# Cross attention: eight heads' queries prepared ahead, the other queries turned inside the attention loop and passed through DRAM

## The chip, the cores and the metric

The kernel runs on one core of a Trainium2 chip. That core has five engines with queues of their own: PE (matrix products and transposes, with weight loads beside them), DVE (vector work), ACT (scalar functions and copies), POOL (a second, slower vector engine that also issues DMAs) and SP (here it issues DMAs alone). An engine works through its queue in order; where an instruction waits for a semaphore, everything behind it on that engine waits too. The metric is the device time of one execution in microseconds. Before the change it is 1894.9 us, the median of three runs (1891.81 to 1895.22).

## The reference

There are 16 batches of 64 tokens with 512 features, and for each batch a context of 1601 keys with 128 features. Three blocks follow each other, each added to its input; the change concerns the first alone:

```
xq = layernorm(x)          -> 32 heads of 16 features
xk = xv = ctx              ->  8 key heads of 16 features; 4 query heads share one
scores = xq . xk / sqrt(16) + mask
x = x + softmax(scores) . xv
x = x + latent_attention(layernorm(x))
x = x + ffn(layernorm(x))
```

Everything is in float32. The scores' product is done on PE in bf16: a query or key is split into three bf16 terms (the rounded value, the rounded rest, and the rest of that), and six products of terms are summed. Six terms of 16 features make a column of 96 rows, so that one product over 96 rows gives the score.

## The kernel before

*Units.* The cross attention has 128 units, one for each batch and key head. A unit has 256 query rows (4 query heads of 64 tokens), in two halves of 128, against 1601 keys. 887 of the 1891.5 us of the span belong to this phase; latent attention and the feed-forward block follow and are not touched.

*Ahead of the loop* (L1127 to L1288) all queries are prepared. X lies in eight tiles of 128 rows (two batches each). DVE takes the layer norm's statistics of all tiles (L1205 to L1218), normalizes a tile (L1232), and DVE, ACT and POOL make its six stacked terms in `q_stack`. PE transposes them (L1285, 32 transposes a tile) into four PSUM buffers `qtp`, and ACT (L1257) and DVE (L1223) copy them to `q_stackT`, 96 rows that stay in SBUF for the whole phase. Meanwhile POOL splits the keys of batch 0 into terms (`split`, L1074 to L1084) and writes them to DRAM (`kparts`, L1089); SP loads values, then the first three units' keys and queries.

*The loop* is written as a step for each unit on each engine, and the engines run at different distances from each other:

- SP's step (i): if i is even, the values of units i-4 and i-3 (`load_v`, L1123, which waits until the products of the two units before them are done), then three key loads (L1113) and a query load (L1117) into the slot that unit i-3 left, then, if i is even, the store of the outputs of an older pair (L1368).
- PE's step (i): scores of the first half (`qk`, L1416); the turning of earlier units (`turn`); scores of the second half; in odd steps the products with the values of two units (`pv`, L1451 and L1456), in even steps the rest of the turning of unit i-1 and the turning back of an output pair (`back`, L1465).
- Turning: a unit's shifted scores are transposed in seven chunks into `tring`, a ring of three PSUM banks: chunks 0 to 2 of the first half, chunk 3 the 65 remaining keys of both halves (the tail, L1431), chunks 4 to 6 of the second half (L1437). A chunk may go into its bank when ACT has read the chunk three before it. The tail's chunk needs only the first half of its bank.
- DVE adds the mask and finds the maxima (L1517), and sums and divides the outputs (L1524, L1527); POOL subtracts the maximum (`move`, L1329), splits the next batch's keys and adds finished outputs to X (L1335); ACT does the exponentials (L1569), takes an output pair (L1574) and norms it (L1580).

SBUF holds three slots of keys and queries, two of values, four of shifted scores. Steps 0 to 7 stand ahead of a hardware loop of six units each.

Of the kernel before, what the change touches and what calls it, by code (L numbers as in the profile page):

```python
# [23 lines left out]
NTERM = len(TERM_Q)  # L24
STACK = NTERM * HD

# [32 lines left out]
FIRST_STEPS = 8  # L59

# [16 lines left out]
def build(nc, a, out):  # L77
    xattn = nc.dram_tensor("xattn_scratch", (NI, P, 2 * HD), F32).ap()
    kparts = nc.dram_tensor("kparts_scratch", (BATCH, 3, P, CTX_LEN), BF16).ap()
    qc_d = nc.dram_tensor("qc_scratch", (AH * AHD, TOK), F32).ap()  # L80
    kc_d = nc.dram_tensor("kc_scratch", (AH * AHD, TOK), F32).ap()

    with ExitStack() as top:
# [6 lines left out]
        phase_cross_attention(nc, a["x"], a["ctx_kT"], a["ctx_v"], a["mask"], X, ident, kparts, xattn, ln)  # L90
# [954 lines left out]
def phase_cross_attention(nc, x, ctx_k, ctx_v, mask, X, ident, kparts, xattn, ln):  # L1045
    with ExitStack() as c:
# [9 lines left out]
        identb = sb("identb", [P, P], BF16)  # L1056
        bn, mv, var, std, rstd, newt = (ln[name] for name in ("bn", "mv", "var", "std", "rstd", "newt"))
        q_stackT = sb("q_stackT", [STACK, BATCH, HEADS, SEQ], BF16)
# [7 lines left out]
        def split(pool, carrier, b, part):  # L1066
# [3 lines left out]
            if part == 0:  # L1070
                wait_count(pool, k_stored, 48 * b)
                pool.wait_ge(k_in, 16 * b + 16)
                carry_wait(pool, carrier)
                g.tensor_copy(kpart[0][:], kfull[:]).then_inc(k_split, 1)  # L1074
            elif part == 3:
                pool.wait_ge(k_split, K_PARTS * b + 3)
                carry_wait(pool, carrier)
                g.tensor_copy(kpart[1][:], kfull[:]).then_inc(k_split, 1)
            elif part < 3:
                pool.wait_ge(k_split, K_PARTS * b + 1)  # L1080
                g.tensor_tensor(kfull[:, half], kfull[:, half], kpart[0][:, half], ALU.subtract).then_inc(k_split, 1)
            else:
                pool.wait_ge(k_split, K_PARTS * b + 4)
# [3 lines left out]
        def store_part(pool, b, q):  # L1087
            pool.wait_ge(k_split, K_PARTS * b + (1, 4, 6)[q])
            pool.dma_start(kparts[bass.ds(b, 1), q].rearrange("o p t -> (o p) t"), kpart[q][:]).then_inc(k_stored, 16)  # L1089
# [11 lines left out]
        qcols = q_stackT[:].rearrange("p b h s -> p (b h s)")  # L1101
        kp = kparts.rearrange("b q (g d) t -> b g q d t", d=HD)

        def load(sp, b, g, j, first, parts_in=None):

            i = b * KV_HEADS + g
            if parts_in is not None:
                sp.wait_ge(*parts_in)
            if not first:
                sp.wait_ge(max_ready, 2 * (i - SLOTS) + 2)  # L1110
            row = 0
            for nq in (3, 2, 1):
                sp.dma_start(kslot[j][row:row + nq * HD, 0:CTX_LEN],  # L1113
                             kp[bass.ds(b, 1), bass.ds(g, 1), 0:nq].rearrange("o u q d t -> (o u q) d t"),
                             ).then_inc(slot_loaded[j], 16)
                row += nq * HD
            sp.dma_start(qslot[j][:].rearrange("p a n -> p (a n)"),  # L1117
                         qcols[:, bass.ds(i * 2 * P, 2 * P)]).then_inc(slot_loaded[j], 16)
# [7 lines left out]

        with ExitStack() as c1:  # L1127
# [533 lines left out]
```

## Time and profile before

| | us |
|---|---|
| median of three runs | 1894.9 (1891.81 to 1895.22) |
| the profiled execution | 1893.0 |
| its span | 1891.5 |
| ahead of the first scores | 52.46 |
| cross attention, end | 887 |
| latent attention and feed-forward | 1004.5 |

| engine | busy in the span | in the attention loop, of 834.60 us |
|---|---|---|
| PE | 1808.4 (96%) | 807.21 |
| DVE | 1275.7 (67%) | 508.41 |
| ACT | 852.9 (45%) | 534.01 |
| POOL | 677.8 (36%) | 598.46 |

The second column is an average over three phases with different limits; the third is the stage that the change touches. A row of a timeline gives the start, the duration, the engine, the line and the operation, and in brackets the idle time ahead of it with what ended it; SPq rows are DMA issues, and their duration is that of issuing. How long the transfer takes to land stands in the view of DMA issues.

### The profile page before, as it was taken

What the parts mean: (1) busy time and instruction counts of PE and PEld (TensorE: products, weight loads), DVE (VectorE), ACT (ScalarE), POOL (GpSimd) and SP (SyncE); (2) the same over time, 40 slices, a digit from 0 to 9 for tenths busy, and PEclk for the clock granted to TensorE, in tenths of its full rate; (3) what the DMA queues carried; (4) which work ended last, traced back from release to release, by engine and by line L of the source; (5) the groups of instructions that cost most, each with busy time, mean ns of one, the idle gap of its engine ahead of it and who ended that gap; (6) DMA issues with size and microseconds to landing.
All of it is one profiled execution on the core that took longest, in us unless ns stands there. A gap on an engine that the chain in (4) does not pass through costs nothing. (4 is left out here: it accounts for less than half of the span.)

```text
span 1891.5 us, 46679 instructions
## 1 busy us (share of the span) xinstructions
PE 1808.4 (96%) x16732; PEld 1159.9 (61%) x16732; DVE 1275.7 (67%) x2142; ACT 852.9 (45%) x1827; POOL 677.8 (36%) x702
## 2 busy tenths in 40 slices
PE   3799999999999999998999999999999999999998
PEld 3577677677667667765465565565556556544545
DVE  8566666665665666666377777777777775599875
ACT  5466666666666666665333333333333333221111
POOL 4677777777777777753000000000000000000000
PEclk9899999999999999999999999999999999999999
DMA  4233434444434433332311111111111111000000
GB/s 150 84 108 113 124 112 125 119 118 117 123 120 122 122 115 113 112 89 66 139 41 36 33 39 37 33 37 37 33 33 40 36 28 35 1 1 6 12 11 17
DMA packets 110403, 134.20 MB, mean 71 GB/s; under 512 B 47184, under 2 KB 79824, under 8 KB 110352
## 3 DMA queue, kind: packets, MB, share of 16 engines
q1 hardware_dynamic: 104208, 100.77, 18.9%
q0 software_dynamic: 6144, 32.79, 5.0%
q8 instruction: 27, 0.44, 0.1%
q14 instruction: 24, 0.20, 0.0%
HBM read 99.16 MB, written 28.06 MB: 67 GB/s over the span
## 5 line engine op out<-in xcount | busy, mean ns | idle before, releaser
L1517 DVE CUSTOM_DVE_ANT_0 shift<-scores,maskrow 128x1601 f32<-128x1601 f32 x256 | 467.7, 1827 | 316.8 <-PE scores L1416 316.8
L1569 ACT ACTIVATE probsT<-tring 128x512 f32<-128x512 f32 (+1 forms) x896 | 444.4, 571 | 152.8 <-PE tring L1437 136.1
L1329 POOL TENSOR_SCALAR shift<-shift,negmax 128x1601 f32<-128x1601 f32 x256 | 411.0, 1609 | 202.2 <-DVE negmax L1517 198.5
L522 PE MATMUL rope_ps<-xT,wslot 128*128 128x512 f32 x1024 | 467.8, 600 | 1.5 <-DVE out_ps L621 1.5
L1437 PE MATMUL tring<-ident,shift 128*128 128x128 f32 x3072 | 393.9, 278 | 10.9 <-POOL shift L1329 8.3
L1437 PEld LDWEIGHTS tring<-ident,shift 128*128 128x128 f32 x3072 | 335.1, 142 | 49.4 <-ACT probsT L1569 14.2
L522 PEld LDWEIGHTS rope_ps<-xT,wslot 128*128 128x128 f32 x1024 | 185.0, 190 | 201.2 <-issue 198.8
L503 POOL COPY vpair<-vnat 64x32 f32 (+1 forms) x256 | 53.0, 207 | 672.0 <-PE out_ps L558 626.3
L1416 PE MATMUL scores<-kslot,qslot 96*128 96x512 bf16 (+1 forms) x1024 | 218.3, 335 | 13.5 <-DVE negmax L1517 7.6
L642 DVE COPY qb<-rope_ps 64x512 f32<-64x512 f32 x128 | 88.9, 695 | 146.0 <-PE rope_ps L522 143.3
L1451 PE MATMUL opsum<-probsT,vslot 128*17 128x256 f32 x3072 | 185.6, 380 | 0.6 <-issue 0.6
L722 ACT ACTIVATE aprobs<-aprobs 128x512 f32<-128x512 f32 x128 | 80.6, 630 | 229.4 <-DVE aprobs L652 229.4
L717 ACT COPY qa<-rope_ps 64x512 f32<-64x512 f32 x128 | 74.0, 578 | 229.9 <-PE rope_ps L522 229.9
L1416 PEld LDWEIGHTS scores<-kslot,qslot 96*128 96x128 bf16 x1024 | 88.1, 97 | 98.0 <-DVE negmax L1517 20.6
L1451 PEld LDWEIGHTS opsum<-probsT,vslot 128*17 128x17 f32 x3072 | 79.3, 97 | 66.5 <-issue 15.8
L998 PE MATMUL up_ps<-wT,rowT 128*128 128x512 f32 (+1 forms) x256 | 103.1, 549 | 5.5 <-ACT rowT L945 5.5
L1574 ACT COPY outT<-opsum 128x512 f32<-128x512 f32 x64 | 37.5, 585 | 145.8 <-PE opsum L1456 145.8
L1010 PE MATMUL down_ps<-wT,hT 128*128 128x512 f32 (+1 forms) x252 | 97.7, 546 | 1.4 <-ACT hT L945 1.4
L652 DVE TENSOR_TENSOR aprobs<-score_ps,rmax 128x512 f32<-128x512 f32 x128 | 88.5, 692 | 5.8
L647 DVE TENSOR_REDUCE rmax<-score_ps 128x8 f32<-128x512 f32 x128 | 87.3, 682 | 5.4 <-PE score_ps L539 5.4
L539 PE MATMUL score_ps<-ka,qa 68*64 68x64 f32 x2048 | 84.6, 225 | 0.0
L548 PEld LDWEIGHTS tr_ps<-ident,aprobs 128*128 128x128 f32 x512 | 61.9, 141 | 34.2 <-issue 33.7
(163 smaller groups left out, 1960.8 us busy)
## 6 DMA issues: line engine op xcount, KB each, us to landing
kparts_scratch<-kpart POOLq DMA_DIRECT2D x48, 400.2 KB, 4.7
kslot<-kparts_scratch SPq DMA_DIRECT2D x128, 150.1 KB
wslot<-in_wq_rope SPq DMA_DIRECT2D x64, 256.0 KB, 2.6
vslot<-in_ctx_v SPq DMA_DIRECT2D x128, 110.5 KB, 2.2
kfull<-in_ctx_kT POOLq DMA_DIRECT2D x16, 800.5 KB, 8.3
kslot<-kparts_scratch SPq DMA_DIRECT2D x128, 100.1 KB
kslot<-kparts_scratch SPq DMA_DIRECT2D x128, 50.0 KB
qslot<-q_stackT SPq DMA_DIRECT2D x128, 48.0 KB
```

The lines of the kernel that those rows point to most:

```text
L522: last = nc.tensor.matmul(rope_ps[half][:], wslot[s][:, ch, :], xT[:, ch, half * 512:(half + 1) * 512], start=(ch == 0), stop=(ch == DC - 1))
L642: v.tensor_copy(q_rows[1][s][ROPE:, half * 512:(half + 1) * 512], rope_ps[half][ROPE:, :]).then_inc(rope_dve[half], 1)
L647: v.tensor_reduce(rmax[h][:], score_ps[h][:], AX_X, ALU.max).then_inc(max_ready[h], 1)
L652: v.tensor_tensor(probs[h][:], score_ps[h][:], rmax[h][:].rearrange("p (a o) -> p a o", o=1).to_broadcast([P, PAIRS, SEQ]), ALU.subtract). ...
L998: last = nc.tensor.matmul(up_ps[g][:, 0:hi - lo], rowT[:, i % 2, ch, :], wT[:, lo // P:hi // P, ch * P:(ch + 1) * P], start=(ch == 0), sto ...
L1010: last = nc.tensor.matmul(down_ps[(i + k) % 2][:, cols], hT[:, ch, :], w1T[:, ch, cols.start // P:cols.stop // P, :], start=(ch == 0), sto ...
L1329: g.tensor_scalar(shift[j][:, 0:CTX_LEN], shift[j][:, 0:CTX_LEN], -1.0, negmax[:, j:j + 1], ALU.mult, ALU.add).then_inc(moved, 1)
L1416: last = nc.tensor.matmul(sc_flat[:, lo:hi], qslot[s][:, h, :], kslot[s][:, lo:hi], start=True, stop=True)
L1437: last = nc.tensor.transpose(tring[:, ring_at(k + 1, chunk), q * P:(q + 1) * P], shift[(2 * k + h) % 4][:, at:at + P], ident[:])
L1451: nc.tensor.matmul(opsum[at:at + HD + 1, lo:lo + 2 * P], vslot[s][:, tile, :], pt[:, tile, :], start=(tile < COL_TILES), stop=False)
L1517: v.tensor_tensor_reduce(out=shift[j][:, 0:CTX_LEN], in0=sc_flat[:, 0:CTX_LEN], in1=maskrow[:], scale=-1.0, scalar=3.0e38, op0=ALU.add, op ...
L1569: a.activation(dst, src, ACT.Exp).then_inc(exped, 1)
```

## The change

Ahead of the loop only tile 0 (batches 0 and 1) is loaded and normalized. Its first eight heads (two key heads, "task 0") are stacked, transposed and copied as before, to a `q_stackT` that now holds only these. The other three quarters of tile 0 (tasks 1 to 3) are split into three terms, transposed as three terms (not six) into PSUM, and copied to `firstT`. The key split of batch 0 moves from POOL to casts on ACT and subtractions on DVE, by halves; unit 0's keys are copied from the parts in SBUF straight into the slot, and POOL writes the parts to DRAM for the others. The tiles 1 to 7 of X are loaded after that, and their statistics are taken by DVE in steps 2 to 4 of the loop.

All queries but task 0 go through a DRAM buffer `qparts` with 96 rows for each tile, head and token: six DMAs (one for each row block of the stack) write the three terms, each as often as the stack has it (`store_terms`). The query load of a unit then reads 96 rows of 4 heads of 64 tokens, with a piece of 128 bytes for each row and head where it was 512 bytes.

The remaining 28 tasks (n = 4 to 31, eight heads of a tile each) run in the loop, one for each pair of units, between units 6 and 61. DVE normalizes (`norm_queries`, step 2n-4), ACT and POOL alternate in making the terms (`first_terms`, `rest`, `second_terms`, `last_term`, step 2n-3), PE transposes three terms into the second half of the tail's ring bank (step 2n-2, ahead of the tail), ACT copies them from there to `turnedT`, of which there is one, and SP writes `turnedT` out (step 2n+2). The copy waits until the stores of the tasks before it have landed; PE's chunk 6, the next that goes into that bank, waits for the copy. The hardware loop is written twice, with tasks for units 8 to 61 and without for the rest.

```diff
+            def take_queries(n, k):
+                act.wait_ge(q_turned, n - QUARTERS + 1)
+                wait_count(act, q_stored, 16 * NTERM * (n - QUARTERS))
+                a.copy(turnedT[:].rearrange("p a n -> p (a n)"), q_turn(k)).then_inc(q_evac, 1)
...
+        def task_at(i):
+            return i // 2 + 1 if 2 * QUARTERS - 2 <= i <= 2 * TASKS - 4 and i % 2 == 0 else None
+        def q_turn(k):
+            return tring[:, ring_at(k, TAIL), 2 * P:4 * P].bitcast(BF16)[:, 0:TERMS * P]
...
+        def store_terms(sp, src, n, stored):
+            t, q = divmod(n, QUARTERS)
+            for row, term in enumerate(TERM_Q):
+                sp.dma_start(qparts[t, row * HD:(row + 1) * HD, 2 * REP * q:2 * REP * (q + 1), :],
+                             src[:, term, :]).then_inc(stored, 16)
+        def store_queries(sp, n):
+            sp.wait_ge(q_evac, n - QUARTERS + 1)
+            store_terms(sp, turnedT, n, q_stored)
...
             def step(i):
                 b, g = divmod(i, KV_HEADS)
                 if i % 2 == 0 and i >= 6:
                     load_v(sp, i - 4, 0, False)
                     load_v(sp, i - 3, 1, False)
-                load(sp, b, g, i % SLOTS, False, (k_stored, 48 * b + 48))
+                load(sp, b, g, i % SLOTS, False)
                 if i % 2 == 0 and i >= 8:
                     store((i - 8) // 2)
                 if b % 2 == 1 and b > 1 and g == 0:
                     load_x(b // 2 - 1)
+                task = task_at(i - 4)
+                if task is not None:
+                    store_queries(sp, task)
+            sp.wait_ge(mask_in, 32)
+            load(sp, 0, 1, 1, True)
+            for j in range(2):
+                load_v(sp, j, j, True)
+            for group, (lo, hi) in enumerate(x_groups):
+                sp.dma_start(X[:, lo:hi], x_tiles[lo:hi].rearrange("t p d -> p t d")).then_inc(x_in[group], 16)
+            for n in range(1, QUARTERS):
+                store_terms(sp, firstT[:, n - 1], n, first_q_stored[n - 1])
+                if n == 1:
+                    load(sp, 0, 2, 2, True)
...
-            def turn(i, k, chunks):
+            def turn(i, k, chunks, task=None):
                 for chunk in chunks:
...
                     wait_count(pe, exped, CHUNKS * i + chunk - RING + 1)
+                    if task is not None and chunk == TAIL:
+                        pe.wait_ge(q_ready, task - QUARTERS + 1)
+                        for term in range(TERMS):
+                            last = nc.tensor.transpose(q_turn(k + 1)[:, term * P:(term + 1) * P], q_terms[:, term, :],
+                                                       identb[:])
+                        last.then_inc(q_turned, 1)
+                    if task is not None and chunk == TAIL + RING:
+                        pe.wait_ge(q_evac, task - QUARTERS + 1)
...
+            def norm_queries(n):
+                wait_count(dve, q_ready, n - QUARTERS)
+                carry_wait(dve, carrier)
+                x_n = X[:].rearrange("p t d -> p (t d)")[:, bass.ds(n * P, P)].rearrange("p (h d) -> p d h", d=HD)
+                v.tensor_scalar(q_norm[:].rearrange("p (d h) -> p d h", d=HD), x_n, q_mean[:, bass.ds(n, 1)], q_rstd[:, bass.ds(n, 1)],
+                                ALU.subtract, ALU.mult).then_inc(q_normed, 1)
...
+            def rest(n):
+                pool.wait_ge(q_first, n - QUARTERS + 1)
+                g.tensor_tensor(q_rest[:], q_norm[:], q_terms[:, 0, :], ALU.subtract).then_inc(q_rested, 1)
+            def last_term(n):
+                pool.wait_ge(q_second, n - QUARTERS + 1)
+                g.tensor_tensor(q_terms[:, 2, :], q_rest[:], q_terms[:, 1, :], ALU.subtract).then_inc(q_ready, 1)
```

SP's queue before, an even step in the attention loop, from its value loads to the output's store:

```order
L1123 DMA vslot<-in_ctx_v 128x221 [waits pv_done] x2
L1113 DMA kslot<-kparts_scratch 48x1x1601 [waits max_ready,k_stored]
L1113 DMA kslot<-kparts_scratch 32x1x1601
L1113 DMA kslot<-kparts_scratch 16x1601
L1117 DMA qslot<-q_stackT 96x256
L1368 DMA xattn_scratch<-outslot 128x2x32 [waits o_done]
```

SP's queue after, the same step; `turnedT` is the one buffer of turned queries, `q_evac` counts ACT's copies into it:

```order
L1163 DMA vslot<-in_ctx_v 128x221 [waits pv_done] x2
L1117 DMA kslot<-kparts_scratch 48x1x1601 [waits max_ready,k_stored]
L1117 DMA kslot<-kparts_scratch 32x1x1601
L1117 DMA kslot<-kparts_scratch 16x1601
L1132 DMA qslot<-qparts_scratch 96x4x64 [waits first_q_stored1]
L1450 DMA xattn_scratch<-outslot 128x2x32 [waits o_done]
L1139 DMA qparts_scratch<-turnedT 16x8x128 [waits q_evac]
L1139 DMA qparts_scratch<-turnedT 16x8x128 x5
```

Six stores now stand at the end of the step, behind the seven DMAs that were there; the query load has another source.

ACT's queue after, in an even step, at the exponentials of the second half (before, these follow each other with nothing between them):

```order
L1727 ACTIVATE probsT<-tring 65x256 [waits t_ready]
L70 ISA [waits q_turned]
L1737 COPY turnedT<-tring 128x384 [waits q_stored]
L1717 REGISTER_ALU
L1727 ACTIVATE probsT<-tring 128x4x128 [waits t_ready]
```

and before:

```order
L1569 ACTIVATE probsT<-tring 65x256 [waits t_ready]
L1559 REGISTER_ALU
L1569 ACTIVATE probsT<-tring 128x4x128 [waits t_ready]
L1559 REGISTER_ALU
L1569 ACTIVATE probsT<-tring 128x4x128 [waits t_ready]
```

The copy stands between the tail's exponential and that of chunk 4; what is behind it on ACT waits with it.

PE's queue before, in an even step, from the scores of the second half to the turning back:

```order
L1416 MATMUL scores<-kslot,qslot 128x65
L1431 MATMUL tring<-ident,shift 65x128 [waits exped,moved]
L1431 MATMUL tring<-ident,shift 65x128
L1437 MATMUL tring<-ident,shift 128x128 [waits exped]
L1437 MATMUL tring<-ident,shift 128x128 x3
L1437 MATMUL tring<-ident,shift 128x128 [waits exped]
L1437 MATMUL tring<-ident,shift 128x128 x3
L1437 MATMUL tring<-ident,shift 128x128 [waits exped]
L1437 MATMUL tring<-ident,shift 128x128 x3
L1465 MATMUL opsum<-ident,outT 128x128 [waits outT_ready]
```

and after:

```order
L1513 MATMUL scores<-kslot,qslot 128x65
L1528 MATMUL tring<-identb,q_terms 128x128 [waits q_terms_ready,exped,moved]
L1528 MATMUL tring<-identb,q_terms 128x128 x2
L1536 MATMUL tring<-ident,shift 65x128 x2
L1542 MATMUL tring<-ident,shift 128x128 [waits exped]
L1542 MATMUL tring<-ident,shift 128x128 x3
L1542 MATMUL tring<-ident,shift 128x128 [waits exped]
L1542 MATMUL tring<-ident,shift 128x128 x3
L1542 MATMUL tring<-ident,shift 128x128 [waits q_evac,exped]
L1542 MATMUL tring<-ident,shift 128x128 x3
L1570 MATMUL opsum<-ident,outT 128x128 [waits outT_ready]
```

Three transposes of query terms are new ahead of the tail, and the last chunk's first transpose waits for `q_evac` as well.

## Rows read from the trace of the kernel before

**Rows 1.** Windows: us, PE, PEld, DVE, ACT, POOL busy, PE clock, DMA share, GB/s
```profile
52.40:887.00 834.60, 807.21 (x8704) 578.96 (x8704) 508.41 (x656) 534.01 (x1218) 598.46 (x412) 0.99 0.38 111
```

**Rows 2.** Timeline of the start: start us, us, engine line operation [idle before <-releaser]
```profile
4.46 1.29 DVE L1205 BATCH_NORM_STATS2 bn<-X 128x6 f32<-128x512 f32 x2 [4.46 <-DMA X<-in_x]
...
20.86 0.55 DVE L1232 TENSOR_SCALAR xq<-X,mv,rstd 128x512 f32<-128x512 f32 x1
...
52.46 0.85 PE L1416 MATMUL scores<-kslot,qslot 96*128 96x512 bf16 x4 [1.82 <-DVE opsum L1508]
```

**Rows 3.** Groups of instructions, 0 to 52.4 us: busy us, mean ns | idle
```profile
L1285 PE MATMUL qtp<-identb,q_stack 128*96 128x128 bf16 x256 | 17.1, 229 | 33.6 <-DVE q_stack L1243 23.9 <-ACT q_stackT L1257 9.7
...
L1239 DVE TENSOR_TENSOR xr<-xq,q_stack 128x512 f32<-128x512 f32 x8 | 5.5, 693 | 0.3
...
L1217 DVE TENSOR_TENSOR rstd<-rstd,newt 128x8 f32<-128x8 f32 x1 | 3.8, 3827 | 0.0
...
L1216 DVE TENSOR_SCALAR newt<-newt 128x8 f32<-128x8 f32 x1 | 0.2, 171 | 0.0
```

**Rows 4.** Timeline of one pair of units, an even and an odd step
```profile
311.97 0.85 PE L1416 MATMUL scores<-kslot,qslot 96*128 96x512 bf16 x4
312.10 0.82 SPq L1123 DMA_DIRECT2D vslot<-in_ctx_v  x2
...
312.65 2.46 PE L1437 MATMUL tring<-ident,shift 128*128 128x128 f32 x20
...
313.01 1.94 SPq L1113 DMA_DIRECT2D kslot<-kparts_scratch  x3
...
315.63 0.41 PE L1431 MATMUL tring<-ident,shift 128*65 128x128 f32 x2
315.64 0.58 SPq L1368 DMA_DIRECT2D xattn_scratch<-outslot  x1
...
315.88 1.47 PE L1437 MATMUL tring<-ident,shift 128*128 128x128 f32 x12
...
316.08 2.01 ACT L1569 ACTIVATE probsT<-tring 65x256 f32<-65x256 f32 x4 [0.20 <-PE tring L1431]
...
317.86 0.55 PEld L1416 LDWEIGHTS scores<-kslot,qslot 96*128 96x128 bf16 x4 [0.30 <-DVE negmax L1517]
...
324.57 0.85 PE L1416 MATMUL scores<-kslot,qslot 96*128 96x512 bf16 x4
```

**Rows 5.** DMA issues: counts, KB, us to landing; last two: the output's store
```profile
kfull<-in_ctx_kT POOLq DMA_DIRECT2D x16, 800.5 KB, 8.3
vslot<-in_ctx_v SPq DMA_DIRECT2D x128, 110.5 KB, 2.2
L1368 SPq DMA_DIRECT2D xattn_scratch<-outslot x64: 359/582/1727, 98.3 to 885.9; - x64
DMA to landing us min/median/max: 1.6/5.1/6.3
```

**Rows 6.** Groups of instructions, 100 to 870 us, ACT's output copy
```profile
L1574 ACT COPY outT<-opsum 128x512 f32<-128x512 f32 x60 | 35.1, 585 | 136.2 <-PE opsum L1456 136.2
```

**Rows 7.** Windows around an idle PE at the loop's start, and the turning there
```profile
65.50:67.50 2.00, 0.16 (x1) 0.13 (x2) 1.69 (x2) 0.00 (x0) 0.12 (x1) 1.00 0.08 30
67.50:69.50 2.00, 2.00 (x10) 1.55 (x9) 0.84 (x1) 0.14 (x1) 2.00 (x2) 0.57 0.09 11
69.50:71.00 1.50, 1.50 (x9) 1.50 (x8) 0.99 (x2) 1.06 (x2) 1.50 (x2) 0.50 0.38 118
...
68.23 3.82 PE L1437 MATMUL tring<-ident,shift 128*128 128x128 f32 x20
```

**Rows 8.** PE's waits, 52 to 880 us: total us, times, longest us
```profile
PE tring L1437 <- POOL shift L1329: 8.3, 14, 0.7
```

**Rows 9.** Groups of instructions, 100 to 870 us, POOL's key subtractions
```profile
L1084 POOL TENSOR_TENSOR kpart<-kfull,kpart 128x800 bf16<-128x800 f32 x14 | 23.9, 1711 | 0.0
```

**Rows 10.** One line's instructions in a later phase: ns least/median/most, first and last start
```profile
L308 DVE TENSOR_SCALAR xn<-X,mv,rstd x8: 528/546/1302, 889.3 to 898.4; 128x512 f32<-128x512 f32 x8
```

More of the change, by code:

```diff
@@ L24 @@
 NTERM = len(TERM_Q)
+TERMS = 3
 STACK = NTERM * HD
@@ new lines, in _ @@
+                act.wait_ge(var_ready, 1)
+                nc.scalar.activation(std[:, 0:1], var[:, 0:1], ACT.Sqrt).then_inc(std_ready, 1)
+                cast(0, 0)
+                act.wait_ge(xq_ready, 1)
+                nc.scalar.copy(by_column(late[:, 0, :]), late_rows(xq[:, P:])).then_inc(late_high, 1)
+                cast(0, 1)
+                act.wait_ge(q1_ready, 1)
+                for term in (1, 2):
+                    nc.scalar.copy(q_stack[:, :, term, :], q_stack[:, :, 0, :]).then_inc(copy_act, 1)
@@ L1466, in back, with step @@
                 last.then_inc(back_ready, 1)
-            def step(i, k, loads, pair, first=0, last=NI):
+            def step(i, k, loads, pair, first=0, last=NI, task=None):
                 def known(unit):
@@ L1527, in output, with step @@
                 v.reciprocal(rinv[:], osum[:, :, HD]).then_inc(rinv_ready, 1)
-            def step(i, k, pair, score=True):
+            def step(i, k, pair, score=True, task=None, ahead=False):
                 if score:
                     add_max(i, k, 0)
+                if ahead:
+                    query_stats(k, 0)
                 if k % 2 == 1 and k >= 5:
@@ new lines, in _ @@
+            for i in range(head):
+                step(i, i, (i - 5) // 2, task=task_at(i + 2), ahead=True)
+            for loops in (range(TASK_LOOPS), range(TASK_LOOPS, (NI - FIRST_STEPS) // STEP_UNITS)):
+                with dve.Fori(loops.start, loops.stop) as m:
+                    for k in range(head, head + STEP_UNITS):
+                        task = task_at(k + 2) if loops.start == 0 else None
+                        step(STEP_UNITS * m + k, k, STEP_UNITS // 2 * m + (k - 5) // 2,
+                             task=None if task is None else 3 * m + task)
@@ L1581, in norm, with first_terms, second_terms, step @@
                                  scale=rinv[:, h:h + 1]).then_inc(o_done, 1)
-            def step(i, k, pair, reused, first=0, last=NI):
+            def first_terms(n):
+                act.wait_ge(q_normed, n - QUARTERS + 1)
+                a.copy(q_terms[:, 0, :], q_norm[:]).then_inc(q_first, 1)
+            def second_terms(n):
+                act.wait_ge(q_rested, n - QUARTERS + 1)
+                a.copy(q_terms[:, 1, :], q_rest[:]).then_inc(q_second, 1)
+            def step(i, k, pair, reused, first=0, last=NI, task=None):
                 def known(unit):
@@ L1594, in step @@
                     if known(k - 1):
-                        for chunk in range(CHUNKS):
+                        for chunk in range(TAIL):
+                            exp(i - 1, k - 1, chunk)
+                    if known(k - 1):
+                        exp(i - 1, k - 1, TAIL)
+                    if task is not None:
+                        take_queries(task, k)
+                    if known(k - 1):
+                        for chunk in range(TAIL + 1, CHUNKS):
                             exp(i - 1, k - 1, chunk)
                 else:
+                    if task is not None:
+                        first_terms(task)
                     if known(k - 1):
```

407 lines of the change are left out of this document (242 added, 165 removed).

## The prediction

> **What bounds the kernel now.** I read the page's busy shares and slices first, then the stretches by stage, then the timeline of the start and of one pair of units, and last the DMA issues. From 52.40 to 887 us PE is busy 807.21 of 834.60 us (97%), with a granted clock of 0.99 [rows 1]: the attention loop is bound by PE, and whatever makes PE stand still inside it is paid in full.
>
> The start is a chain of the whole query preparation: statistics from 4.46 us, normalizing at 20.86, and scores only at 52.46 [rows 2]. Between lie 256 transposes into PSUM, 17.1 us busy in all (0.067 each) with 33.6 us of waiting for DVE and ACT [rows 3]. A start that prepares less can give part of this back.
>
> In the loop one pair of units takes 324.57 - 311.97 = 12.60 us [rows 4]. I call the start of the even step S (311.97 here). SP starts the two value loads of that step at S+0.13, as they wait until the products of the step before are done; then come three key loads (to S+2.98), the query load and the output's store (S+3.67 to S+4.25). Each issue takes about 0.6 us. PE begins the last turning of the step at S+3.66 (tail chunk), and the three full chunks behind it at S+3.91, 1.47 us in all: the third of them, chunk 6, at S+3.91+0.98 = S+4.89. At the end of the step PE's weights wait 0.30 us for DVE's maximum: that is all the slack there is.
>
> **The change, part by part.** *Start.* Seven of eight tiles leave the block ahead of the loop, and the key split goes from POOL to ACT and DVE. One X tile instead of two has to land: between 3.5 us (my choice) and the 4.46 of now [rows 2]. Statistics (0.65) and nine small operations follow, which can take 0.17 each, but of which one took 3.83 us [rows 3]; the key subtractions that POOL ran then are gone, so I take 0.2 each. With 0.55 for the normalizing the first query rows exist at about 7 us. The key chain is the longer one. 800 KB of keys took 8.3 us to land [rows 5]; in two halves, issued by SP behind a smaller X, I take 7.5 for the first use. Then, by halves, come casts on ACT and four subtractions of 800 columns on DVE. 512 columns took 693 ns on DVE [rows 3], 800 take 1.08; with casts of 0.8 between, the last part is there at 13.5 to 14.5. One issue (0.65) and a landing like the value load's 2.2 [rows 5] make 17.0, and the block's end 17.5. Bounds: 15, if the halves overlap fully, and 21, if keys land only after 8.3 us of transfer and small operations stay slow. First scores go from 52.46 to 17.5: **-35.0** (-37.5 to -31.5).
>
> *First units.* Behind the start SP issues some 30 DMAs (12 loads, 18 stores of first queries) at 0.65 = 19.5 us before unit 3's keys, with landing 39; unit 3 is wanted at 17.5 + 3 x 6.3 = 36.4. That costs about 2.5. DVE gets statistics of seven tiles and a chain of small operations in steps 2 to 4, ACT a table load: 2 more. **+4.5** (0, if all of it lies beside PE, to 9).
>
> *Tasks.* 28 tasks run in units 6 to 61. Each puts a normalizing step on DVE, two casts and a copy on ACT, two subtractions on POOL, three bf16 transposes on PE (0.067 each, 0.2) and six DMAs on SP. PE's chunk 6 needs the ring bank whose free half holds the transposed queries, so it now waits for ACT's copy of them; ACT's copy waits until the *task before's* six stores have landed, since there is one buffer for them. Those six stand in SP's step two units later, whose first instruction waits for the products of the unit before. That is SP's step which runs at the same time as the PE step in which the copy stands [rows 4]: the stores come behind seven DMAs, from S+4.25 on. So the copy doesn't meet a store issued one pair earlier; it meets one that has not been issued yet.
>
> Six issues at 0.58 + 0.05 [rows 4]: the last starts at S+4.30 + 5 x 0.63 = S+7.45. Its landing is not in the trace; the nearest rows are the output's store, also SBUF to DRAM from SP, which took 1.6, 5.1 and 6.3 us (least, median, most), and the value load with 2.2 [rows 5]. I take 2.5, as the store of 32 KB in 128 pieces is plain and the median of 5.1 belongs to rows whose pieces are 64 bytes long: landed at S+9.95. ACT's copy, 128x384 beside a 128x512 copy of 585 ns [rows 6], takes 0.48; 0.2 for the way to PE as in the row of ACT's first exponential [rows 4]. Chunk 6 starts at S+10.63 instead of S+4.89: 5.74, less the slack of 0.30, **5.45**. Bounds of this wait: issues at 0.36 each (the least) and landing in 1.6 give S+8.15 and 3.6; landing in 5.1 gives S+12.55 and 8.05. ACT's exponentials of chunks 4 and 5 stand behind the copy on its queue, and PE's next unit needs them; they need 1.0 us, in which PE turns chunk 6, turns back and computes scores, so I add nothing.
>
> The Trainium skill, page "DMA: Bandwidth & Descriptors", section "Anatomy of one DMA — SWDGE (gpsimd) path", gives a transfer some 2.0 us fixed, most of it the receipt of the write, plus its bytes over 436 GB/s. For 32 KB that is an estimate of 2.1 us, 0.4 less than I take, 27 x 0.4 = 11 us less in all; the trace's store rows at 1.6 to 6.3 [rows 5] hold it.
>
> Then the clock. Before, PE stood from 65.5 to 67.5 (0.16 us busy); in the 2.0 us after that its granted clock was 0.57 and in the next 1.5 us 0.50, that is 1.2 GHz, and 20 transposes took 3.82 us [rows 7] where the pair above has 2.46 [rows 4]. A stall of over 5 us in each pair should do this each time: 1.36 by the transposes, 2.0 x 0.43 + 1.5 x 0.5 = 1.6 by the windows, 0 if it doesn't fall. I take **1.25**.
>
> So 6.7 a task. Task 4 waits for no store; tasks 5 to 31 do: 27 x 6.7 = **+181**. In these stretches POOL is never late, so half of its present 8.3 us of stalls [rows 8] goes: **-4**. The other work of a task (DVE's, POOL's two subtractions at about 0.4, from 1711 ns for 800 columns [rows 9]) lies inside the stall and costs nothing there. After unit 61 the loop is as it was, except that queries come from DRAM in 128-byte pieces, a load that is issued three units ahead.
>
> Sum against the profiled execution (1893.0; the runs' median is 1.9 above): 1893.0 - 35.0 + 4.5 + 181 - 4 = 2039.5, **2040**.
>
> **Rivals.** *B, a short wait.* Stores issue at 0.36 and land in 1.6, and the clock hardly falls: 27 x 3.75 = 101, 1959.5. For it: the least values of the rows; against: 64 issues with a median of 0.58 [rows 5]. *C, slow landing.* The six stores share the engines with three key loads and land like the output's: 8.05 + 1.6 = 9.65, x 27 = 261, 2119. For it is the median of 5.1, against it the value load's 2.2.
>
> *D, the other side: faster.* The copy finds the stores landed, because SP runs a step ahead of where I put it. From what point: if the last store lands before S+4.2, that is, if the stores are issued in the PE step before. Then a task costs 0.2 on PE (27 x 0.2 = 5.4), and POOL's eight subtractions a batch (3.4), half of them late, 7 x 1.7 = 12: 1893 - 35 + 4.5 + 17 = 1879.5. Against it: the value loads at S+0.13 stand ahead of them in each pair [rows 4].
>
> *E, the port.* As D, but DVE's normalizing is held by POOL. In a later phase the same kind of operation took up to 1302 ns against a median of 546 [rows 10], which I put down to POOL's work beside it. In two of four tasks of a batch two splits of 1711 ns stand back to back on POOL [rows 9]; if the normalizing waits 3.1 each, 7 x 6.3 = 44: 1923.5. The Trainium skill, "SBUF — State Buffer", section "Who interferes with whom", says the shared pair is an exclusive lock and the loser waits for the whole instruction. The stretched row fits that, and in my forecast such a wait is hidden behind the stores.
>
> **How the numbers follow.** Forecast 0.73; B 0.08; C 0.09; D 0.06; E 0.03; the rest (0.01) lies between D and E. D is the only faster one: 0.06. Within 0.2%, about what a measurement of this kernel can tell from no change, there is 0.02, from E or a mild wait with a good start; slower 0.92. The forecast's own range, from the bounds of landing, issue and clock, goes from 27 x 4.3 to 27 x 8.8 about the rest: 1975 to 2096. To reach part of C I take 1975 to 2105.
>
> **What would show it.** ACT's copy of the turned queries idle for about 5 us before it in each pair of units 8 to 61, ended by the store's DMA; PE idle before its chunk 6, ended by that copy; a pair of about 19.3 us there and 12.6 after; granted clock dips in each of these pairs; first scores at 17.5; attention's end at about 887 + 147 = 1034; latent attention and the rest unchanged. It is wrong if the pairs with a task stay under 13.5 us, or if what ends PE's wait is DVE or POOL.

## The result, and the profile after

The changed kernel takes 2092.89 us (median of four runs, 2090.61 to 2098.57) beside 1894.33 us for the one before: 1.1055 times the time, with a 95% interval of 1.103 to 1.108. It is slower by 198.6 us, where 145 us had been forecast; the time lies in the range of 1975 to 2105.

The page of the profiled execution (2093.0 us, span 2091.4) shows the loss without any working: engines, then the granted clock in 40 slices.

```profile
span 2091.4 us, 46797 instructions
PE 1856.6 (89%) x16577; PEld 1196.8 (57%) x16577; DVE 1282.1 (61%) x2141; ACT 863.9 (41%) x1884; POOL 684.4 (33%) x747
...
PEclk9988888788879999999999999999999999999999
```

PE's share fell from 96% to 89%, and the clock is at 7 or 8 tenths in slices 3 to 12, that is from about 105 to 630 us. Two stretches of the changed kernel, the pairs of units with tasks 5 to 31 and what follows of the attention (columns as in [rows 1]):

```profile
88.60:654.30 565.70, 399.18 (x3758) 292.59 (x3753) 239.81 (x296) 252.48 (x592) 281.43 (x235) 0.83 0.31 83
654.30:1089.00 434.70, 422.49 (x4601) 302.67 (x4594) 265.67 (x349) 282.64 (x647) 301.34 (x206) 1.00 0.39 107
```

The same units in the kernel before:

```profile
107.40:453.10 345.70, 338.26 (x3678) 242.75 (x3672) 212.34 (x270) 224.35 (x513) 260.71 (x182) 1.00 0.41 120
453.10:887.00 433.90, 421.71 (x4602) 302.94 (x4594) 265.67 (x349) 282.61 (x647) 301.10 (x206) 1.00 0.37 107
```

The 27 pairs take 565.7 us instead of 345.7: +220.0, or 8.15 each. PE's idle time in them is 166.5 instead of 7.4 (+159.1, 5.89 a pair), its busy time +60.9 (2.26 a pair). Behind them the two kernels run alike. The whole account, from the starts of PE's scores: first scores at 22.07 instead of 52.46 [rows 2], -30.4; units 0 to 7 in 66.5 instead of 54.9 us, +11.6; the 27 pairs, +220.0; the other pairs, +0.7; latent attention and the rest, -2.0. The sum is +199.9, as the spans have it.

What PE and ACT wait for, 15 to 1090 us (us in total, times, longest):

```profile
PE tring L1542 <- ACT turnedT L1737: 165.6, 27, 9.6
PE scores L1513 <- DMA qslot<-qparts_scratch: 8.6, 2, 5.9
...
PE tring L1542 <- POOL shift L1388: 4.1, 7, 0.7
PE scores L1513 <- DMA qslot<-q_stackT: 3.2, 1, 3.2
...
ACT turnedT L1737 <- DMA qparts_scratch<-turnedT: 161.1, 27, 9.4
```

Twenty-seven waits of PE for ACT's copy, and twenty-seven of that copy for the stores of the task before it. POOL's 14 waits [rows 8] are 7. One pair in the timeline, to be laid beside [rows 4]; S is 380.52 here:

```profile
380.52 0.85 PE L1513 MATMUL scores<-kslot,qslot 96*128 96x512 bf16 x4
380.65 0.83 SPq L1163 DMA_DIRECT2D vslot<-in_ctx_v  x2
...
383.99 0.68 SPq L1450 DMA_DIRECT2D xattn_scratch<-outslot  x1
...
384.71 3.80 SPq L1139 DMA_DIRECT2D qparts_scratch<-turnedT  x6
...
391.45 0.48 ACT L1737 COPY turnedT<-tring 128x384 bf16<-128x384 bf16 x1 [6.29 <-DMA qparts_scratch<-turnedT]
...
392.08 1.09 PE L1542 MATMUL tring<-ident,shift 128*128 128x128 f32 x4 [6.46 <-ACT turnedT L1737]
...
401.60 0.85 PE L1513 MATMUL scores<-kslot,qslot 96*128 96x512 bf16 x4
```

SP reaches the stores at S+4.2, behind its other seven DMAs; the copy runs at S+10.9; chunk 6 starts at S+11.6 instead of S+4.9, and its four transposes take 1.09 us. The clock around it (windows of the same pair):

```profile
385.60:392.05 6.45, 0.02 (x1) 0.01 (x1) 4.22 (x3) 0.60 (x2) 4.32 (x4) 0.77 0.56 152
392.05:394.00 1.95, 1.92 (x9) 1.85 (x10) 0.00 (x0) 1.65 (x4) 0.00 (x0) 0.50 0.93 309
394.00:396.00 2.00, 2.00 (x10) 1.21 (x8) 0.48 (x1) 0.00 (x0) 0.00 (x0) 0.53 0.53 130
396.00:398.00 2.00, 1.95 (x17) 1.55 (x16) 1.88 (x4) 1.75 (x4) 0.44 (x1) 1.00 0.13 48
```

PE works for almost four microseconds at half its clock (1.2 GHz) before 2.4 GHz come back.

### The profile page after: what moved, and what is told of

The parts are those of the page before. It is cut to its first block and busy times, and to the rows that moved or that the text cites. A ratio compares the mean times of both kernels' runs of the same rounds, so it can differ in the third digit from the quotient of the medians.

```text
span 2091.4 us, 46797 instructions
## 1 busy us (share of the span) xinstructions
PE 1856.6 (89%) x16577; PEld 1196.8 (57%) x16577; DVE 1282.1 (61%) x2141; ACT 863.9 (41%) x1884; POOL 684.4 (33%) x747
## 5 line engine op out<-in xcount | busy, mean ns | idle before, releaser
L1542 PE MATMUL tring<-ident,shift 128*128 128x128 f32 x3072 | 431.0, 292 | 173.9 <-ACT turnedT L1737 165.6
L1727 ACT ACTIVATE probsT<-tring 128x512 f32<-128x512 f32 (+1 forms) x896 | 449.5, 571 | 200.0 <-PE tring L1542 179.4
L1542 PEld LDWEIGHTS tring<-ident,shift 128*128 128x128 f32 x3072 | 363.0, 151 | 222.2 <-issue 185.7
L1513 PE MATMUL scores<-kslot,qslot 96*128 96x512 bf16 (+1 forms) x1024 | 238.6, 359 | 24.2 <-DMA qslot<-qparts_scratch 8.6
L647 DVE COPY qb<-rope_ps 64x512 f32<-64x512 f32 x128 | 88.9, 695 | 145.0 <-PE rope_ps L527 142.9
L1513 PEld LDWEIGHTS scores<-kslot,qslot 96*128 96x128 bf16 x1024 | 96.8, 104 | 113.9 <-issue 17.7
L1556 PEld LDWEIGHTS opsum<-probsT,vslot 128*17 128x17 f32 x3072 | 79.4, 97 | 66.5 <-issue 15.8
L544 PE MATMUL score_ps<-kb,qb 128*64 128x64 f32 x2048 | 81.5, 222 | 0.0
```

The costliest lines, as they stand in the source:

```text
L544: last = nc.tensor.matmul(score_ps[h][rows, b // 2, :], q_rows[h][s][:, tok], k_rows[h][s][:, tok], start=True, stop=True)
L647: v.tensor_copy(q_rows[1][s][ROPE:, half * 512:(half + 1) * 512], rope_ps[half][ROPE:, :]).then_inc(rope_dve[half], 1)
L1513: last = nc.tensor.matmul(sc_flat[:, lo:hi], qslot[s][:, h, :], kslot[s][:, lo:hi], start=True, stop=True)
L1542: last = nc.tensor.transpose(tring[:, ring_at(k + 1, chunk), q * P:(q + 1) * P], shift[(2 * k + h) % 4][:, at:at + P], ident[:])
L1556: nc.tensor.matmul(opsum[at:at + HD + 1, lo:lo + 2 * P], vslot[s][:, tile, :], pt[:, tile, :], start=(tile < COL_TILES), stop=False)
L1727: a.activation(dst, src, ACT.Exp).then_inc(exped, 1)
```

## The experiments

**1. The stores one pair earlier.** One number, which places a task's six stores in SP's queue:

```diff
-                task = task_at(i - 4)
+                task = task_at(i - 2)
```

> The six stores of a task stand one pair earlier in SP's queue (SP's step 2n instead of 2n+2), all else as in the changed kernel. Theory (the copy waits because the stores of the task before are issued in the very PE step in which it wants the buffer): the stores are issued about 5 to 10 us after the start of the even step S of their own task and land before S+12.6, so the next copy finds them landed; ACT's wait for them falls from 161 us to under 5, a pair with a task takes about 12.6 + 0.33 (three transposes) = 12.9, clock 1.00, total 2092.9 - 27 x 7.8 = about 1882. Rival 1 (the stores land slowly because they share the DMA engines with key loads and 128-byte query pieces): 1 to 4 us of wait are left in each pair, 1930 to 2000. Rival 2 (the tasks' work on DVE and POOL costs in itself, for instance the 3.54 us that DVE's normalizing takes beside POOL's subtractions): the store wait goes, but pairs stay at 14 or more, total above 1915.

Measured: 1904.9 us (1.0062 of before, 1.0039 to 1.0085). The changed kernel's loss of 198 us falls to 12. The copy waits for nothing any more; one line's instructions, with an empty list of what it waited for:

```profile
L1737 ACT COPY turnedT<-tring x28: 464/464/465, 80.6 to 454.6; 128x384 bf16<-128x384 bf16 x28
```

So the theory holds for the wait, and rival 1 falls: the stores land in time although they share the DMA engines with everything that they shared them with before. But the total is 23 us above the expectation. Of the 27 pairs 15 take 12.8 us, the others 13.7 to 18.4; together they last 374.8 us, 29.1 more than before. Part of rival 2 is in there. One of the late pairs:

```profile
270.19 3.18 POOL L1388 TENSOR_SCALAR shift<-shift,negmax 128x1601 f32<-128x1601 f32 x2
...
270.93 4.02 DVE L1686 TENSOR_SCALAR q_norm<-X,q_mean,q_rstd 128x128 f32 x1
...
273.32 1.51 POOL L1086 CAST kpart<-kfull 128x1601 bf16<-128x1601 f32 x1
...
274.98 0.30 ACT L1748 CAST q_terms<-q_norm 128x128 bf16<-128x128 f32 x1 [3.34 <-DVE q_norm L1686]
...
275.83 0.43 PE L1536 MATMUL tring<-ident,shift 128*65 128x128 f32 x2 [2.38 <-ACT probsT L1727]
```

DVE's normalizing, 0.385 us at the median, lasts 4.02 us here: it ends at 274.95, when POOL's three instructions (two shifts and a cast, back to back until 274.83) are through. ACT's cast waits for it and holds the exponentials, PE waits for those, 2.38 us. The Trainium skill, "SBUF — State Buffer", section "Who interferes with whom", says that a DVE operation which takes the shared port pair and a GpSimd instruction exclude each other for the whole instruction, and names tensor_scalar among the operations that can. The trace agrees: 4.02 against 0.385 us.

**2. Three buffers instead of one.** SP's order is left as in the changed kernel:

```diff
-        turnedT = sb("turnedT", [P, TERMS, P], BF16)
+        turnedT = [sb(f"turnedT{i}", [P, TERMS, P], BF16) for i in range(3)]
...
-                wait_count(act, q_stored, 16 * NTERM * (n - QUARTERS))
+                act.wait_ge(q_stored[t % 3], 16 * NTERM * (m + (t - 1) // 3))
```

> Three buffers for the turned queries instead of one, each with a semaphore of its own; SP's queue is left in the changed kernel's order. Theory (one buffer and its stores' place together make the wait): the copy now waits for the stores of three tasks before, long landed, so total as in the run with earlier stores, about 1882 (within 5 us). Rival 1 (slow landing): also no wait, so this run alone does not tell; together with the other it does: this one at 1882 and the other at 1930 or more. Rival 2 (work on DVE and POOL): above 1915 in both.

Measured: 1905.88 us (1.0058, 1.0035 to 1.0081), the same as experiment 1, and as far above the expected 1882. Either remedy is enough: it takes the late stores *and* the single buffer to make the wait.

**3. The stores ahead of the key loads.**

```diff
                     load_v(sp, i - 3, 1, False)
+                task = task_at(i - 4)
+                if task is not None:
+                    store_queries(sp, task)
                 load(sp, b, g, i % SLOTS, False)
...
-                task = task_at(i - 4)
-                if task is not None:
-                    store_queries(sp, task)
```

> The six stores stay in SP's step 2n+2 but stand directly behind the two value loads, ahead of the key loads, the query load and the output's store. Theory: the first starts at S+1.0, the last at S+4.2 and lands at S+6.6, so ACT's wait falls from 6.0 to about 1.9 us a task and PE's idle time to about 2.0; a pair takes 12.6 + 0.33 + 2.0 = 14.9 if the clock holds and 16.8 if it falls for as long as after the long wait; total 1935 to 1990. Rival 1 (slow landing because of shared DMA engines): the stores now run ahead of the loads, the wait goes nearly to zero and the pair to 13: 1885. Rival 2 (work on DVE and POOL): little changes in what is left, pairs of 17 or more.

Measured: 1944.52 us (1.0262, 1.0237 to 1.0287), in the theory's range. A pair from its timeline (S is 301.29), with the windows behind the wait:

```profile
302.30 3.80 SPq L1139 DMA_DIRECT2D qparts_scratch<-turnedT  x6
...
307.46 0.48 ACT L1736 COPY turnedT<-tring 128x384 bf16<-128x384 bf16 x1 [1.53 <-DMA qparts_scratch<-turnedT]
...
308.08 0.63 PE L1541 MATMUL tring<-ident,shift 128*128 128x128 f32 x4 [1.70 <-ACT turnedT L1736]
```

```profile
307.00:309.00 2.00, 0.92 (x9) 0.93 (x10) 2.00 (x3) 1.54 (x4) 1.95 (x3) 1.00 0.67 186
309.00:311.00 2.00, 2.00 (x18) 1.57 (x15) 2.00 (x2) 0.80 (x3) 2.00 (x2) 1.00 0.44 107
```

The wait follows the place in SP's queue: the stores begin at S+1.0 instead of S+4.2, the last of six also lands sooner (1.9 us at the median instead of 2.5), and PE's wait falls from 6.46 to 1.70 us. Two thirds of the pairs take 14.2 to 14.6 us, the theory's case with the clock held: the windows have 1.00. The others take up to 17.6, with queries that now land late behind the stores (PE waits for these 22.3 us in nine places, start included). So a wait of 1.7 us in each pair costs its own length here, and one of 6 us costs 2 us more than its length.

**4. PE kept busy in the wait.**

```diff
                     if task is not None and chunk == TAIL + RING:
+                        pe.wait_ge(max_ready, 2 * i + 4)
+                        for _ in range(36):
+                            nc.tensor.transpose(sc_flat[:, 0:P], ident[:], ident[:])
                         pe.wait_ge(q_evac, task - QUARTERS + 1)
```

> The changed kernel with 36 transposes of the identity added on PE in front of its wait for the copy, into the scores' bank (their result is used by nothing); they take 4.5 to 5 us at full clock, so the wait for the copy stays nearly as it is while PE is not idle. Theory (some 1.9 us of the 8.15 us that a task costs are the granted clock, which falls to 0.5 behind the idle time): the clock stays at 1.00, a pair takes 21.1 - 1.9 = 19.2, total 2092.9 - 27 x 1.9 = about 2042. Rival 3 (the 1.9 us are ACT's exponentials that queue up behind the copy, and the later start of the next pair's maxima): pair and total as in the changed kernel, 2085 to 2100, or longer if the transposes stick out.

Measured: 2052.9 us (1.0834, 1.0808 to 1.0860), 40 us less with more work. A pair of 17.8 us:

```profile
346.64 4.15 PE L1534 MATMUL scores<-ident 128*128 128x128 f32 x36 [0.80 <-DVE negmax L1626]
350.42 0.48 ACT L1740 COPY turnedT<-tring 128x384 bf16<-128x384 bf16 x1 [5.03 <-DMA qparts_scratch<-turnedT]
350.95 0.66 PE L1545 MATMUL tring<-ident,shift 128*128 128x128 f32 x4 [0.16 <-ACT turnedT L1740]
```

```profile
351.00:354.00 3.00, 3.00 (x25) 2.58 (x26) 1.11 (x1) 2.33 (x6) 0.36 (x1) 1.00 0.62 195
```

The copy still waits for the stores for 161.2 us over all, but chunk 6 runs in 0.66 us instead of 1.09 and the clock stays at 1.00. Rival 3 falls: that part of the loss is the clock. The 27 pairs give back 51.7 us (514.0 instead of 565.7, from the starts of PE's scores), as the theory has it (27 x 1.9); the transposes end at 350.8 while the copy is through at 350.9, so they do not stick out here. Only the three pairs with SP's loads of finished outputs (see 8) still take 23.9 to 24.5 us, since their wait is up to 4.6 us longer than the 36 transposes. That the total misses the expected 2042 by 11 us comes from outside these pairs: units 0 to 7 last 7.6 us longer, 4.7 of it in the step of task 4, which has no wait to fill, and the phases behind the attention, which the edit does not touch, last 4.9 us longer in this profile.

**5. The second batch's keys loaded later** (on top of experiment 1).

```diff
                 store_first(2)
-                load_ctx(pool, 1)
...
             every = range(KV_HEADS)
+            load_ctx(pool, 1)
```

> The version with earlier stores (1904.9), and POOL's load of the second batch's keys (800 KB) moved from the block ahead of the loop to the first thing POOL does in the loop. Theory (the block's end at 21.9 instead of 17.5 us is this load: it shares the DMA engines with unit 0's last key rows, and the block ends with it): first scores at 18 instead of 21.5, total about 1901. Rival (the start is bound by the chain of casts, subtractions and the landing of the key rows themselves): first scores stay at 20.5 to 21.5, total within 1.5 of 1904.9.

In the changed kernel the end of the start looks like this (timeline):

```profile
13.46 1.34 SPq L1206 DMA_DIRECT2D kslot<-kpart  x1
13.62 0.54 POOL L1100 DMA_DIRECT2D kfull<-in_ctx_kT  x1
...
22.04 0.14 PEld L1513 LDWEIGHTS scores<-kslot,qslot 96*128 96x128 bf16 x2 [7.99 <-DMA kslot<-kpart]
22.07 1.50 PE L1513 MATMUL scores<-kslot,qslot 96*128 96x512 bf16 x4 [7.75 <-PEq L1170]
```

and with the edit like this:

```profile
13.88 0.61 SPq L1206 DMA_DIRECT2D kslot<-kpart  x1
...
17.68 0.14 PEld L1513 LDWEIGHTS scores<-kslot,qslot 96*128 96x128 bf16 x2 [3.39 <-DMA kslot<-kpart]
17.71 1.50 PE L1513 MATMUL scores<-kslot,qslot 96*128 96x512 bf16 x4 [3.15 <-PEq L1170]
18.05 0.54 POOL L1100 DMA_DIRECT2D kfull<-in_ctx_kT  x1 [4.19 <-DMA kslot<-kpart]
```

First scores stand at 17.71 instead of the 21.5 of experiment 1. PE's first weights wait for the last key rows until 22.04 in the changed kernel, 8.6 us behind their issue at 13.46, and until 17.68 with the edit, 3.8 behind 13.88: the theory's mechanism is right, 800 KB of a later batch held up the first. But the run takes 1902.32 us (1.0043, 1.0029 to 1.0057), which cannot be told from 1904.9: the fifth pair of units (unit 8) starts at 88.8 us against 88.9. The gain is given back within the first units, which wait for their own loads instead (6.2 us for unit 1's).

**6. SP's queue at the start reordered** (on top of 5): task 1's stores and unit 2's loads ahead of X, the other first stores behind units 3 and 5.

```diff
             load(sp, 0, 1, 1, True)
+            store_terms(sp, firstT[:, 0], 1, first_q_stored[0])
             for j in range(2):
                 load_v(sp, j, j, True)
+            load(sp, 0, 2, 2, True)
...
-            for n in range(1, QUARTERS):
-                store_terms(sp, firstT[:, n - 1], n, first_q_stored[n - 1])
-                if n == 1:
-                    load(sp, 0, 2, 2, True)
             for i in range(SLOTS, NI):
                 step(i)
+                if i in (3, 5):
+                    n = (i + 1) // 2
+                    store_terms(sp, firstT[:, n - 1], n, first_q_stored[n - 1])
```

> The run before, and SP's queue at the start reordered: unit 1's loads, task 1's six stores, the value loads, unit 2's loads, then X; the twelve stores of tasks 2 and 3 behind the loads of units 3 and 5. Theory (units 0 to 7 take 67 us where they took 55 before, because units 1 and 2 wait 3.8 and 5.9 us for queries that stand behind X's 1.75 MB and the stores): the 5.9 us wait falls to about 2, units 0 to 7 take 60 to 63, total 4 to 7 below the run before: about 1895. Rival (these units are slow because the whole transfer volume, DVE's statistics or the clock bound them): units 0 to 7 stay at 65 to 68, total as the run before.

Measured: 1894.97 us (1.0017, 1.0006 to 1.0029), 7.4 below the run before it. Units 0 to 7 take 62.0 us instead of 71.1, and unit 8 starts at 80.5. The order of SP's queue held these units, by 9 us; now experiment 5's gain arrives too. They still take 7.1 us more than the 54.9 before.

**7. The normalizing on ACT** (on top of 1 alone).

```diff
-                v.tensor_scalar(q_norm[:].rearrange("p (d h) -> p d h", d=HD), x_n, q_mean[:, bass.ds(n, 1)], q_rstd[:, bass.ds(n, 1)],
-                                ALU.subtract, ALU.mult).then_inc(q_normed, 1)
...
+                a.activation(q_norm[:].rearrange("p (d h) -> p d h", d=HD), x_n, ACT.Identity,
+                             bias=q_mean[:, bass.ds(n, 1)], scale=q_rstd[:, bass.ds(n, 1)]).then_inc(q_normed, 1)
```

> The version with earlier stores (1904.9), with the queries' normalizing moved from DVE to ACT (an activation with scale and bias; the bias, minus mean times rstd, is made once). Theory (what is left of the tasks' cost, 1.08 us a pair beside the former 12.6 to 13.4, is mostly DVE's normalizing of 0.38 us that lasts 2.6 to 4.0 us while POOL's instructions run, which holds DVE's next maximum, ACT's casts and PE's tail chunk): pairs of 14 to 17 us with a task go, what is left is 0.33 a pair and POOL's waits, total 1904.9 - 12 to 18 = 1887 to 1893. Rival (the left-over is from queries that land late in 128-byte pieces and from POOL's own subtractions): total 1900 to 1905.

Measured: 1900.25 us (1.0045, 1.0029 to 1.0060), 4.7 less, a third of what was expected. It lies at the fast end of the rival's range, and its interval overlaps that of experiment 1 (1.0039 to 1.0085): the gain in the total is hardly clear of noise. The operation itself is steady now, ACT's against DVE's of experiment 1 (ns least, median, most):

```profile
L1744 ACT ACTIVATE q_norm<-X,q_mean,q_rstd x28: 603/620/627, 67.7 to 436.8; 128x128 f32 x27, 128x128 f32<-128x128 f32 x1
```

```profile
L1686 DVE TENSOR_SCALAR q_norm<-X,q_mean,q_rstd x28: 382/385/4034, 69.1 to 443.0; 128x128 f32 x27, 128x128 f32<-128x128 f32 x1
```

The 27 pairs take 367.7 us instead of 374.8. The waits for ACT's exponentials at the tail are gone, those for POOL's shifting stay, and three waits for queries of 2 to 4.2 us with the slow clock behind them remain.

**8. All together, and SP's loads of outputs one step later.** The edits of 5, 6 and 7 on top of 1:

> Earlier stores, the later load of keys, the reordered start of SP's queue and the normalizing on ACT together. Theory: the gains add: 1904.9 - 3.5 - 6 - 15 = about 1880, faster than the kernel before by 0.6%. Rival (a common bound, the DMA engines, lies under all three): less than half of the sum, 1892 or more.

Measured: 1889.96 us (0.9983, 0.9972 to 0.9994). 14.9 us of the expected 24.5 came, more than half, so no common bound: the measured gains, 9.9 by experiments 5 and 6 together and 4.7 by 7, add up to 14.6. What was left stood out in the timeline, once in each two batches:

```profile
397.95 5.19 SPq L1462 DMA_DIRECT2D xa_slot<-xattn_scratch  x3
...
403.18 3.84 SPq L1139 DMA_DIRECT2D qparts_scratch<-turnedT  x6
407.12 1.99 SPq L1117 DMA_DIRECT2D kslot<-kparts_scratch  x3
...
409.16 0.41 SPq L1132 DMA_DIRECT2D qslot<-qparts_scratch  x1
...
415.17 1.09 PE L1514 MATMUL scores<-kslot,qslot 96*128 96x512 bf16 x4 [3.48 <-DMA qslot<-qparts_scratch]
```

SP issues for nine microseconds, and the next unit's keys and queries come behind that. So the loads of outputs were moved by one step, away from the stores:

```diff
-                if b % 2 == 1 and b > 1 and g == 0:
+                if b % 2 == 1 and b > 1 and g == 1:
                     load_x(b // 2 - 1)
```

> The run with all four edits (1890.0), and SP's loads of finished outputs (four DMAs, 4.5 us of issuing, once in two batches) moved one step later, from the even step that also issues a task's six stores to the odd step behind it. Theory (in three pairs SP issues the four loads and the six stores, 8.3 us, ahead of the next unit's keys and queries, which then land 2.6 to 3.5 us late; PE's wait and the slower clock behind it make pairs of 15.6, 18.6 and 17.8 us): the three waits go, these pairs take 12.8 to 13.5, total 1890.0 - 10 to 13 = about 1879, faster than before by 0.7%. Rival (the query loads are late because their 128-byte pieces run beside the key loads of that batch's split): the waits stay or move by a pair, total 1887 to 1892.

Measured: 1886.26 us (0.9954, 0.9941 to 0.9968), the fastest version, 0.5% below the kernel before. None of PE's waits for queries is left in the pairs with tasks; the pairs of 15.6, 18.6 and 17.8 us are 14.7, 14.2 and 14.7. That is 8.4 us less in these three, but the total fell by 3.7 only, a third of what was expected: POOL is now late by 1.3 to 1.8 us in these pairs, the 27 pairs together last 6.6 us less in the profile (361.9 instead of 368.5), and the phases behind the attention, which the edit does not touch, last 2.9 us more. The windows of the start's units, the 27 pairs and the rest of the attention:

```profile
16.90:81.40 64.50, 50.09 (x441) 35.08 (x442) 41.09 (x62) 33.10 (x68) 38.51 (x30) 0.95 0.49 143
81.40:443.30 361.90, 345.88 (x3760) 247.12 (x3755) 212.39 (x270) 258.26 (x618) 281.77 (x235) 1.00 0.47 129
443.30:878.00 434.70, 422.37 (x4598) 302.65 (x4594) 265.71 (x349) 282.76 (x647) 301.61 (x206) 1.00 0.40 107
```

The 27 pairs still cost 16.2 us more than before (361.9 against 345.7). The shortest pairs take 12.75 us instead of 12.60, which is some 4 us in 27 pairs; most of the rest is POOL's shifting, for which PE waits 16.5 us in the whole loop instead of 8.3 [rows 8]. The attention's last pair starts 9.0 us earlier than before (852.9 against 861.9), but the profiled execution (1889.4, the slowest of its five) has 5 us more in the later phases, which none of the edits touch. From the last pair's start to the end the eleven profiles take 1027.4 to 1034.7 us, so a few microseconds of one profile say little on an edit; what makes them differ is open.

## Why the prediction was right, and where its steps missed

- *The mechanism held as it was put.* The copy meets stores that SP has only just begun to issue; PE's chunk 6 waits for the copy; task 4 does not wait and tasks 5 to 31 do; the pairs return to 12.6 us behind task 31. Experiments 1, 2 and 3 show it from three sides: the place of the stores, the number of buffers, and a wait that shrinks with the DMAs ahead of the stores. Of the rivals, D and E (no wait) fell, B (short) and C (2119) as well.
- *The total* lies 53 us above the forecast and 12 us from the end of the range. The terms that missed, start (4.6 us), first units (7.1) and pairs (43), all missed to the slow side, so nothing cancelled; it was the width of the range that held them.
- *The store's landing* was taken as 2.5 us; over all stores it took 1.9, 2.4 and 6.9 (least, median, most), and the 6.9 belongs to the first queries' stores at the start: those of the 27 pairs took 4.1 at most.

```profile
L1139 SPq DMA_DIRECT2D qparts_scratch<-turnedT x168: 532/598/989, 93.3 to 661.7; - x168
L1139 SPq DMA_DIRECT2D qparts_scratch<-firstT x18: 583/599/678, 26.8 to 44.4; - x18
...
DMA to landing us min/median/max: 1.9/2.4/6.9
```

  The Trainium skill, "DMA: Bandwidth & Descriptors", section "Anatomy of one DMA — SWDGE (gpsimd) path", gave the prediction an estimate of 2.1. Its figure is for DMAs that GpSimd issues, and these are SP's; it lies between the least and the median measured here, so either value would have done. The output's store of [rows 5] stayed at 5.3 us; its pieces are 128 bytes, not 64 as the prediction says, half of those of the queries' store.
- *The wait's size*: forecast 5.45 us net of the slack, measured 5.89 more idle time a pair. In 24 of the 27 pairs it is about what was worked out: PE waits 5.7 us (165.6 less three times about 9.4, divided by 24), and chunk 6 starts at S+10.8 on average (forecast S+10.63); the step that failed is the list of what stands ahead of the stores. It left out SP's four loads of finished outputs, 4.5 us of issuing, which stand there in three of the pairs and make their waits 9.3 to 9.6. That is some 11 us. One bound does not come out of its own terms: 4.30 + 5 x 0.41 + 1.6 is S+7.95, a wait of 3.4 and not 3.6.
- *The clock* was sized at 1.25 us a task, with 1.6 as its upper bound; PE's busy time grew by 2.26 a task. At most 0.33 of it are the three transposes, so the clock took at least 1.93 (52 us in all instead of 34). The bound came from one place of the old trace; here the slow clock lasted longer. Experiment 4 gave back 51.7 us in these pairs by keeping PE busy.
- *The three transposes* were left out of the sum as hidden in the wait, and in the changed kernel they are: chunk 6 starts when the copy is through, and the copy waits for stores that SP issues from S+4.2 on. Without the wait they show: the plain pairs of experiment 1 take 12.8 us, not 12.6.
- *The start* was put at 17.5 us with 21 as the latest; it came at 22.07. The chain itself went as forecast (normalizing at 6.13, the last key rows issued at 13.46). The step that failed is the landing of those rows, 2.2 us by the value load: PE waited for them until 22.04, and the next batch's 800 KB, issued 0.16 us later, were not looked at. Experiment 5 has 17.71 without them.
- *The first units* cost 11.6 us instead of 4.5 (outside the bound of 9): the queue of 30 DMAs was seen, but priced for unit 3 alone, while units 1 and 2 waited 3.2 and 5.9 us for queries. With experiment 6's queue it is 7.1 instead of 11.6, behind an earlier start.
- *POOL*: -4, and PE's waits for it went from 8.3 to 4.1 us.

By PE's idle and busy time the 220 us are 159 idle, some 52 of clock and at most 9 of transposes. The forecast for the same pairs was 177.

Rival E, the port, has a sequel. In the changed kernel the normalizing is stretched too (up to 3.54 us), and ACT waits for it 0.2 us in all, as the prediction had it: hidden behind the stores. With the stores moved it became visible, as ACT waits of 17.0 us in seven tasks, for which PE waited 8.4 us in six; by experiment 7 it is worth about 4.7 us of the total. The 44 us at which it was priced were too much, because only seven of the 28 held ACT up.

## What to carry to other kernels

A buffer that is freed by a DMA is free only when that DMA has *landed*, and before one asks how long it takes to land one must ask when its queue gets to issue it: find the issuing instruction's step, and what stands ahead of it there, including what stands there only in some iterations. Where an in-order engine sits between such a wait and the bounding engine, moving the store by one pair in the program, or giving it more buffers (three here), was worth 188 or 187 us here. Time gained ahead of a loop is kept only if the loads behind it keep up; and removing one wait uncovers the next one, so the same sum has to be made again.

## What the runs showed that was not expected

- An idle time of 5 to 9.5 us of PE in each pair brought the granted clock to 0.50 for almost four microseconds, some 1.9 us a task; waits of 1.7 us in each pair left it at 1.00 (experiment 3). In the old trace an idle time of 2.0 us was followed by 0.57 and 0.50 [rows 7]. What tells these apart is not shown.
- 36 transposes in each pair whose result nothing uses made the kernel 40 us faster (2092.9 to 2052.9).
- One DVE operation of 0.385 us lasted up to 4.03 us beside POOL's instructions (experiment 1), in seven of 28 cases long enough for ACT to wait for it.
